# Reordering cell products, cell sums and low parts in the recurrent stage of a fused graph network

**Profiler page.** The page is one execution under the profiler, slowest core; times in us unless marked ns, Lnnn a source line. Parts: engine busy times, 40 slices in busy tenths (PEclk is TensorE's granted clock), DMA queues, the critical chain, the costliest instruction groups (busy, mean ns, idle before and its releaser), DMA issues.

```text
span 240.5 us, 5240 instructions; the slowest of 8 cores (237.4 to 240.5 us)
## 1 busy us (share of the span) xinstructions
PE 215.2 (89%) x1439; PEld 132.8 (55%) x1439; DVE 194.7 (81%) x440; ACT 179.4 (75%) x317; POOL 64.0 (27%) x80
## 2 busy tenths in 40 slices
PE   5799999999989789999999899999869798899930
PEld 5766666666657233444444678764444565676620
DVE  1579999999999789999998485488785987877882
ACT  3389999999984999999997483486855676676352
POOL 3486766767530000000000189100000000000141
PEclk9799999999999999999999999999988999999995
DMA  5965555589100000000000000000000000000013
GB/s 132 274 162 142 158 142 132 143 190 297 51 0 3 0 0 0 3 0 3 0 0 0 0 4 0 3 0 0 1 4 0 0 3 0 4 1 0 3 46 132
DMA packets 6796, 12.22 MB, mean 51 GB/s; under 512 B 880, under 2 KB 2032, under 8 KB 6640
## 3 DMA queue, kind: packets, MB, share of 16 engines
q1 hardware_dynamic: 6624, 11.82, 18.2%
q10 hardware_dynamic: 144, 0.07, 0.1%
HBM read 10.83 MB, written 1.05 MB: 49 GB/s over the span
## 4 chain that ended last, share of the span: by engine, by line
PE 54%; DVE 19%; issue 11%; ACT 10%; POOL 2%; DMA 1%; DVEq 1%; ACTq 0%; POOLq 0%
PE ps L682 8%; PE ps L657 4%; PE ps L655 4%; PE ps L654 4%; ACT store L944 4%; DVE store L1320 3%; PE ps L642 3%; PE ps L641 3%; PE ps L795 2%; PE ps L640 2%; PE ps L804 2%; PE ps L796 2%; DVE chan_st L1144 2%; ACT store L994 2%; PE ps L733 2%
## 5 line engine op out<-in xcount | busy, mean ns | idle before, releaser
L994 ACT ACTIVATE store<-ps,gate_bias 128x256 f32<-128x256 f32 (+2 forms) x78 | 37.6, 559 | 5.1 <-PE ps L833 3.8
L916 ACT ACTIVATE store<-ps 128x512 f32<-128x512 f32 x64 | 36.8, 601 | 5.3 <-DVE chan_st L1144 3.5
L1144 DVE BATCH_NORM_STATS2 chan_st<-store 128x6 f32<-128x512 f32 x62 | 39.5, 676 | 0.0
L601 POOL TENSOR_TENSOR half_ring<-x_ring,half_ring 128x512 f16<-128x512 f32 x28 | 32.5, 1167 | 16.8 <-ACT half_ring L921 16.8
L944 ACT ACTIVATE store<-store,bn_shift,bn_scale 128x1024 f32<-128x1024 f32 (+1 forms) x33 | 36.7, 1188 | 0.0
L682 PE MATMUL ps<-store,w_rows 128*128 128x512 f32 x64 | 30.6, 599 | 2.8 <-ACT store L944 1.7
L579 POOL TENSOR_TENSOR ln_rstd<-ln_var,minus_half 128x4 f32<-128x4 f32 x8 | 8.2, 1029 | 83.5 <-DVE ln_minus_mean L1245 83.3
L795 PE MATMUL ps<-store,lstm 128*128 128x256 f16 (+5 forms) x102 | 25.4, 287 | 2.9 <-DVE store L1320 2.4
L1002 ACT ACTIVATE store<-store 128x256 f32<-128x256 f32 (+2 forms) x32 | 12.4, 414 | 20.1 <-DVE store L1310 12.8
L796 PE MATMUL ps<-store,lstm 128*128 128x256 f16 (+5 forms) x102 | 25.8, 289 | 0.0
L1064 DVE TENSOR_TENSOR agg<-ps,agg 128x512 f16<-128x512 f32 x32 | 21.7, 677 | 4.8 <-ACT agg L908 4.5
(11 more groups left out here) (144 smaller groups left out, 460.5 us busy)
## 6 DMA issues: line engine op xcount, KB each, us to landing
x_ring<-x_nbd SPq DMA_DIRECT2D x28, 256.0 KB, 4.1
rows<-x_nbd SPq DMA_DIRECT2D x4, 256.0 KB, 8.2
lstm_rows<-wih_t SPq DMA_DIRECT2D x1, 1024.0 KB, 10.1
lstm_rows<-whh_t SPq DMA_DIRECT2D x1, 768.0 KB, 12.1
out<-rows SPq DMA_DIRECT2D x3, 256.0 KB, 2.0
w_rows<-w_t SPq DMA_DIRECT2D x2, 128.0 KB, 4.6
out<-rows SPq DMA_DIRECT2D x2, 128.0 KB, 2.7
wg_sb<-wg SPq DMA_DIRECT2D x2, 64.0 KB, 3.0
```

The costliest lines, as they stand in the source:

```text
L601: nc.gpsimd.tensor_tensor(lo, x_rows(c), hi, ALU.subtract).then_inc(x_lo_done, 1)
L916: nc.scalar.activation(store[:, h, c * BANK:(c + 1) * BANK], ps[:, CH_BANKS[c % CH_RING][h], :], ACT.Copy).then_inc(chan_stored, 1)
L994: nc.scalar.activation(unit_act(n, gate), ps[:, u.banks[j], 0:u.cols], ACT.Tanh if gate == G else ACT.Sigmoid, bias=gate_bias[:, row:row + ...
L1144: nc.vector.bn_stats(chan_st[:, h, c, :], stored)\
```

**Starting point.**

| what | value |
|---|---|
| time, median of 3 runs | 241.44 us (241.19 to 264.74) |
| profiled execution, its own time | 242.12 us |
| its span on the slowest core | 240.5 us (eight cores: 237.4 to 240.5) |
| TensorE matmul busy | 215.2 us, 89% |
| VectorE busy | 194.7 us, 81% |
| ScalarE busy | 179.4 us, 75% |
| GpSimd busy | 64.0 us, 27% |
| mean granted TensorE clock, slowest core | 0.972 |

**Reference program.**

```python
# layer 0: normalized adjacency, two linear maps with batch norm, residual, layer norm
agg = einsum('nm,bmd->bnd', A_hat, x)
h   = relu(batchnorm(agg @ W1.T + b1)); out = batchnorm(h @ W2.T + b2)
x   = layernorm(x + out)
# layer 1: two graph convolutions, then LSTMs over windows of 1, 2, 3, 4 time steps
h = relu(einsum('ts,bsh->bth', adj, x @ Wg0 + bg0))
h = relu(einsum('ts,bsh->bth', adj, h @ Wg1 + bg1))
for p in 1..4:
    wins = h[:, :nw*p].reshape(B*nw, p, H)          # nw = T // p
    # p steps, zero start: g = x_t@Wih.T + h@Whh.T + bias; i, f, gg, o = split(g)
    # c = sigmoid(f)*c + sigmoid(i)*tanh(gg); h = sigmoid(o)*tanh(c)
    h[:, p-1::p] = last hidden state of each window
x = layernorm(x + h)
```

**Patch.** On VectorE, a list names the units whose cell products are issued ahead of the low part of the unit before (1, 2, 4, 6, 7, 9, 11, 13, 15 to 20; before: 8, 9, 11, 12, 14, 15, 17 to 20), and another those whose sum is issued there too (6, 7, 9, 11, 20, of which 6 and 7 are first steps with no sum). The low part of unit 4 is issued between the sum of unit 5 and its hidden state, that of unit 2 behind that of unit 3. On TensorE, the high-half input matmuls of units 8 and 11 run ahead with four gates instead of two. In the first batch norm, the last chunk's second half is stored first and its statistics are taken from the stored copy, as in the other chunks.

```diff
-GATES_AHEAD = 2
+GATES_AHEAD = {4: 2, 8: 4, 11: 4, 14: 2, 17: 2}
+PRODUCTS_AHEAD = (1, 2, 4, 6, 7, 9, 11, 13, 15, 16, 17, 18, 19, 20)
+SUMS_AHEAD = (6, 7, 9, 11, 20)
+LOW_WITHIN, LOW_BEHIND = {5: 4}, {3: 2}
+LOW_ORDER = [0, 1, 3, 2] + list(range(4, len(UNITS)))
@@
 def gates_ahead(n):
-    if n == 0 or not UNITS[n - 1].first or UNITS[n - 1].p == 1 or UNITS[n].first and UNITS[n].p > 1:
-        return 0
-    return GATES_AHEAD
-
-
-def products_ahead(n):
-
-    return 0 < n < len(UNITS) and UNITS[n - 1].p > 1 and not UNITS[n].first and UNITS[n].stream != UNITS[n - 1].stream
+    return GATES_AHEAD.get(n, 0)
@@
         def wait_lo(eng, n):
-            eng.wait_ge(lo_done, n + 1)
+            eng.wait_ge(lo_done, LOW_ORDER.index(n) + 1)
@@
             def store_channels(c, h):
-                if c == CHUNKS - 1:
+                if (c, h) == (CHUNKS - 1, 0):
                     act.wait_ge(chan_stats, HALVES * c + h + 1)
@@
                 for h in range(HALVES):
-                    if c == CHUNKS - 1:
+                    if (c, h) == (CHUNKS - 1, 0):
                         dve.wait_ge(chan_summed, HALVES * c + h + 1)
@@
-                    if not products_ahead(n):
+                    if n not in PRODUCTS_AHEAD:
                         cell_products(n)
-                    cell_sum(n)
+                    if n not in SUMS_AHEAD:
+                        cell_sum(n)
+                    if n in LOW_WITHIN:
+                        hidden_low(LOW_WITHIN[n])
@@
                     hidden_high(n)
-                    if products_ahead(n + 1):
+                    if n + 1 in PRODUCTS_AHEAD:
                         cell_products(n + 1)
-                    hidden_low(n)
+                    if n + 1 in SUMS_AHEAD:
+                        cell_sum(n + 1)
+                    if n not in LOW_WITHIN.values() and n not in LOW_BEHIND.values():
+                        hidden_low(n)
+                    if n in LOW_BEHIND:
+                        hidden_low(LOW_BEHIND[n])
```

**After the run.** Change in run time: -1.5%.

The changed kernel takes 237.6 us (median of 4 runs, 237.35 to 238.28) against 241.31 us in the same session: a ratio of 0.9846, 95% interval 0.9819 to 0.9873, which is 3.7 us. The highest run before, 264.74 us, had a disturbed die and is left out of the ratio.

The account below looks back on a forecast made before the run. The prediction took the recurrent part as a loop over ScalarE, VectorE and TensorE, with low parts on VectorE delaying cells. Gross 6.7 us less 1.7 returning as TensorE waits leaves 5.0, giving 236.4 us, range 234.4 to 238.8.

Parts of the forecast that it names:

- larger chance: Outcome for the whole kernel: faster by over 2% 0.52, within 2% 0.45, slower by over 2% 0.03.
- low parts stood in the way of the cells: Recurrent part, VectorE in program order: low parts ahead of a unit's cell delay its tanh; unit 2's low part takes 0.69 us.
- gross gain: Recurrent part: 3.0 us early first steps, 1.2 units 3 and 5, 0.8 units 13 and 16, 1.7 later sums; 6.7 us.
- units 3 and 5: Recurrent part, VectorE: these units no longer have a low part ahead of them, worth 1.2 us.
- the share that comes back: TensorE needs the later low parts for the next gates: a quarter of the gross, 1.7 us, returns as waits.
- four gates ahead fill idle TensorE: TensorE, recurrent part: four gates run ahead instead of two only fill idle time; no gain counted.
- the drop of the clock stays: TensorE, 172 to 186 us: core 0's granted 0.88 assumed to stay, because TensorE still waits for low parts there.
- the time without the drop: Whole kernel: if the granted clock's drop between 172 and 186 us goes, the time is nearer 235 us.
- The danger named: Units 7 to 10: idle TensorE, lasting low clock, eight matmuls blocking unit 7's low half; about 242 us, not faster.
- the few tenths forecast: Normalization: the last chunk's store is worth a few tenths of a us at most.

**Why the prediction was right in direction and its gain about a third too large.**

The forecast was 236.4 us, a gain of 5.0 us; the measured gain is 3.7. Its larger chance, 0.52, was on more than 2%, and the kernel became 1.5% faster.

The main cause of the 3.7 us is the new order on VectorE in units 1 to 7: the cell of the next unit is issued ahead of the previous unit's low part, and the low parts of units 2 and 4 stand behind cells. With that alone the kernel took 239.03 us against 241.53, 2.4 us less. The later units' order alone gave 0.65 us, the four gates run ahead about 0.5 us (238.31 us with two gates; within the intervals, but 0.6 to 1.3 us in the traces), and the batch norm 0.35 us, read from the trace, since no run had it alone. Their sum, 3.9 us, is the measured 3.7 within the error.

The 2.4 us of the early order holds two things. At full clock the recurrent part, from the first gates to the last, went from 69.9 to 68.8 us with it alone. Where the clock falls it went from up to 71.3 to 69.3 us, and the fall came on two cores instead of seven; why it cost less there is not shown. At full clock the four gates are worth the most, 1.3 us (68.0 us with two, 66.7 with four), ahead of the early order, 1.1 us, and the later one, 0.7 us (69.87 to 69.2).

- **That low parts stood in the way of the cells was right.** The forecast took them as on the path because ScalarE waited for VectorE's cells. Those waits fell from 19.4 to 9.9 us. The gross gain was sized at 6.7 us and was 9.5. Unit by unit, the waits before the tanh (core 0 before, core 3 after) show where the excess lies: units 3 and 5 lost 2.1 us of wait instead of 1.2, and units 10, 12 and 14, which had no term in the forecast, lost 1.3 us, while their gates began to wait 0.64, 0.53 and 0.45 us for TensorE.
- **The step that failed is the share that comes back.** The forecast let a quarter of the gross gain, 1.7 us, return as waits for TensorE, because the low parts come later and the next gate sums need them. The waits of ScalarE for matmuls with the low half rose from 5.1 to 9.9 us, 4.8 us, half of the gross gain; at full clock they rose by as much, from 3.7 to 8.8 us. Of the 4.8 us, 3.6 lie in units 5 to 12: the gates of unit 7 alone wait 2.09 us where they had waited for nothing. Net 4.7 us of waits went. That this is near the forecast's 5.0 is luck: both terms were too small, by 2.8 and 3.1 us. The recurrent part became 3.45 us shorter, 1.25 us less than the net; 0.9 us of that is that ScalarE's busy time there reads 48.26 instead of 47.38 us, which the forecast did not count and which stays unexplained.
- **That four gates ahead fill idle TensorE was right, that this is worth nothing was wrong.** With two gates the recurrent part of the changed kernel was 68.0 us instead of 66.7 at full clock. With four gates in the kernel before, nothing came of it in the time: 241.26 against 241.51 us, and 0.24 us of the recurrent part at full clock. The step is worth something only once the cells come early and TensorE waits for low parts of the units before; then the four gates fill a wait of 0.80 us and shorten one of 1.43 to 0.86 us.
- **That the drop of the clock stays was right, and its price was nearly so, but the reason given does not fit the trace.** The forecast took it that TensorE waits for low parts there. In the kernel before it waited 0.59 us for the low part of unit 4, and then 2.03 us for the high half of unit 5's hidden state (L1320; core 0):

```profile
174.59 0.51 PE L804 MATMUL ps<-store,lstm 128*128 128x256 f16 x3 [0.59 <-DVE store L1328]
177.78 0.23 PE L795 MATMUL ps<-store,lstm 128*128 128x168 f16 x1 [2.03 <-DVE store L1320]
```

The change put the long wait on the low part of unit 4. On six of eight cores the granted clock fell to the lower of its two levels, 1.2 GHz, after TensorE had waited 1.96 us for that low part; matmuls of 512 columns then stood 0.43 us apart instead of 0.215. With seven matmuls of ones in that gap, all eight cores stayed at 2.4 GHz there in the profiled execution and the kernel took 236.55 us, a ratio 0.0053 or 1.3 us lower; the recurrent part was 1.2 us shorter on the cores that had dropped. The forecast had put the time without the drop near 235, 1.4 us under its own 236.4. The Trainium skill (TensorE: Matmul & The Clock Gate, "HAM oscillation — how this bites in real kernels") describes a kernel in which longer waits, for DMA, let the array be throttled, so that the next burst of matmuls starts cold. The trace agrees in kind, with 1.96 us of waiting and the 0.43 us spacing behind it. The drop does not explain the shortfall, since the kernel before paid for it too, 1.46 us on core 0 (71.33 us of recurrent part against 69.87 on the core that kept the full clock).
- **The danger named was half there.** Low parts that come later do leave TensorE idle, and the eight matmuls run ahead for unit 8 do stand ahead of unit 7's low half (its gates waited 2.09 us on a core with the drop, 0.57 us on one without). It did not eat the gain: the gates of unit 8 still came 2.06 us earlier on cores with the drop. There the eight matmuls neither helped nor hurt that unit, since with two gates ahead its gates came at the same time; at full clock they brought them 0.7 us earlier (26.97 against 27.70 us after the first gates).
- **The batch norm was worth the few tenths forecast**: 3.36 us instead of 3.71 from the last chunk's first statistics to the first ReLU.

Moving the low part of unit 4 back ahead of unit 5's cell alone gave 237.23 us, not told apart from the change: TensorE then waited 2.02 us for the high part of unit 5 instead of 1.96 us for the low part. VectorE has to deliver both, and the order only chooses which one TensorE waits for. It stays open why the clock falls on some cores and not on others after the same wait: in the changed kernel cores 0 and 1 waited 1.95 and 1.96 us there and kept the full clock, and in the kernel before all eight waited 2.03 to 2.04 us and one kept it.

**What to carry to other kernels.**

Where three engines go round in a ring, moving work out of one engine's way saves its waits and lengthens another's: read the consumer's waits by releaser over the whole stage before and after. What is moved may feed another member of the ring: here half of the gain came back that way. Test a companion step (here the gates run ahead) in the new order, since in the old one it may show nothing. Where TensorE waits some 2 us in such a ring, matmuls on idle operands that fit inside the wait can be worth as much as another reordering: here 1.3 us.

**What the runs showed that was not expected.**

- With seven filler matmuls (14 passes, 1.72 us) in the 1.96 us wait the granted clock fell on none of eight cores in the profiled execution instead of on six; 0.40 us of waiting was left.
- The number of cores on which the clock falls differed between close variants, in the one profiled execution of each: seven before, six after, two with the early order alone, three with the low part of unit 4 back, five each with the later order alone and with two gates. Each fall cost between 0.4 and 1.7 us of the recurrent part, and cores reach that part up to 2.3 us apart, so these kernels are best compared by the recurrent part of the cores that kept the full clock.
